# One pipeline of 64 jobs in eight even slots, for two attention layers of a conditioned network

## The chip, the cores and the metric

The kernel runs on one core of a Trainium2 chip. The metric is the device time of one execution in microseconds, taken as the median of several. One further execution is profiled, and all durations below come from it.

## The reference, cut to what matters

```python
# x: (32, 256, 256) fp32, cond: (32, 256). 16 heads of 16 channels.
# layer 0 (rotary attention and gated FFN, modulated RMS norms)
nx = ada_rmsnorm(x, cond)                     # norm * weight * (1 + scale(cond)) + shift(cond)
q, k, v = nx @ wq + bq, nx @ wk + bk, nx @ wv + bv
q, k = rope(q), rope(k)                       # q * cos + rotate_half(q) * sin
x = x + softmax(q k^T / 4) v @ wo + bo
nx = ada_rmsnorm(x, cond)
x = x + (gelu(nx @ w_gate) * (nx @ w_up)) @ w_down      # 256 -> 1024 -> 256
# layer 1 (plain attention, modulated layer norms, no FFN)
h = gamma(cond) * layernorm(x) + beta(cond)
q, k, v = h @ Wq.T + bq, h @ Wk.T + bk, h @ Wv.T + bv
h1 = x + (softmax(q k^T) / 16) v @ Wp.T + bp
out = gamma(cond) * layernorm(h1) + beta(cond) + h1
```

The logits are large (weights are scaled up), so the softmax subtracts each row's maximum, and the products have to be near fp32.

## The kernel before

One job is one of the 32 sequences of 256 tokens in one layer. The first loop runs over the sequences of layer 0 and writes `mid` to HBM, the second runs over those of layer 1. An iteration `i` holds work of several jobs at once: in layer 0 the loads, norm and turn for job `i+2`, the projections of q, k, v for `i+1`, the scores for `i`, the transposed scores, exponentials and PV for `i-1`, output projection and FFN for `i-2`, the end of the down projection for `i-3`.

**Attention.** Heads are taken two at a time, so a job has eight slots. In slot `sl`, TensorE makes the scores of two heads (`scores`, L403) into `s_pair`; VectorE takes the row maxima of all four blocks in one reduction (`maxima`, L759); the next slot's scores wait for it, since there is one `s_pair`. The negated maxima of four slots are turned by TensorE (`max_turn`), copied by ScalarE (`take_m`, L1120) and put by SyncE as a 49th row into the stack (`max_rows`, L1435), so that the transposed scores (`scores_t`, L416) come out with the maximum already subtracted, into `t_pair`. ScalarE takes their exponential (L1073) into `probs`, and after every second slot `pv` (L427) multiplies them with the values; a row of ones gives the sums.

**The stack.** To keep precision with f32r products, q and k are split into a high and a low part (`qk_higher` on ScalarE, `qk_lower` on VectorE, L855), and SyncE copies the parts into 48 partitions a head (`build_stack`, L1428): six DMAs for each half of the heads, half 0 for slots 0 to 3, half 1 for slots 4 to 7. Three stacks stand in a ring.

**Dense products.** `exact` (L353 to L355) makes one fp32 product out of three f32r products of split operands (`wh`, `wl` for weights, `nah`, `nal` and others for activations). Layer 0 has 64 such triples a job (192 matmuls): 12 for q, k and v, 4 for the output, 32 for gate and up, 16 for down. Layer 1 has 16 triples. Three banks `d_bank` go round among all dense uses. A plain fp32 product is used only in the setup and for the bias row (L384): two matmul instructions in the records for each.

**Order.** Each engine has its own program, written out by hand. An iteration of layer 0 has a first part with the eight slots of scores (with one dense piece in most) and a second part without scores: the FFN's gate and up products, gelu, the turns. In layer 1 there is only the first part. SyncE issues all DMAs in one queue, in order, and waits in it: load_x, load_res, the swap of partitions for the rotary embedding (layer 0), build_stack half 0, maxima rows half 0, build_stack half 1, maxima rows half 1, in layer 1 with load_gs and store ahead of them and load_res behind the first maxima rows. POOL takes the root of the variance (a power), the two rotary steps, the bias row's addition and layer 1's final row operations.

**Between the layers** the weights of layer 1 are loaded and split into `wh[0]`, `wl[0]` while the last jobs' FFN is finished.

## Time and profile before

| | |
|---|---|
| median of 3 runs | 2031.01 us (2026.89 to 2040.22) |
| profiled execution, its own time | 2032.76 us |
| its span, first to last instruction | 2030.9 us |
| mean granted TensorE clock | 0.965 |
| TensorE busy | 1832.9 us, 90% |
| VectorE busy | 1472.1 us, 72% |
| ScalarE busy | 1193.3 us, 59% |
| POOL busy | 516.9 us, 25% |
| DMA, share of 16 engines' time | 53.6% (SyncE's queue) |

The span is the part that the trace sees; it is 1.9 us short of the execution's time. Busy shares are averages over a stage with an FFN (to about 1300 us) and one without. The granted clock is told as a share of 2.4 GHz; the chip grants either all of it or half, so a value in between is a mean over time. Matmul ends are modelled with the pipeline's latency, so distances are read from start to start.

### The profile page before, as it was taken

To read this page: it belongs to the slowest core of one execution; us is meant where nothing else is said; L and a number is where in the kernel's file an instruction comes from. 1 tells how busy PE (TensorE), PEld (TensorE's weight loads), DVE (VectorE), ACT (ScalarE), POOL (GpSimd) and SP (SyncE) were. 2 spreads that over 40 slices of the span, in tenths; PEclk is the share of its full clock that TensorE was granted. 3 is DMA by queue.
4 is the path that set the end of the run, shared out by engine and by line. 5 is a ranking of instruction groups with operands and counts; after the bars stand their busy time and mean duration, and the time that the engine had idled before them with its cause. 6 is when DMAs were issued, how large, how long until landed. Compare 5 with 4: busy or idle time off the path is not lost.

```text
span 2030.9 us, 48922 instructions
## 1 busy us (share of the span) xinstructions
PE 1832.9 (90%) x17232; PEld 1493.7 (74%) x17232; DVE 1472.1 (72%) x2701; ACT 1193.3 (59%) x1963; POOL 516.9 (25%) x457
## 2 busy tenths in 40 slices
PE   5689999899999999999999999978999999999995
PEld 4478788788878877887887887876666666666663
DVE  5666767667676767667676766457898888989884
ACT  3345555555555555555555555536767777777773
POOL 4212221221222122112212211101232323333333
PEclk8689999999999999999999999999999999999998
DMA  6554453354344434444543543146878788887872
GB/s 184 84 74 74 78 81 67 67 85 74 69 77 79 71 69 79 80 69 73 85 71 67 81 72 58 43 63 105 139 127 136 126 137 127 136 133 127 135 123 61
DMA packets 168420, 187.25 MB, mean 92 GB/s; under 512 B 20994, under 2 KB 138290, under 8 KB 167636
## 3 DMA queue, kind: packets, MB, share of 16 engines
q1 hardware_dynamic: 168276, 185.06, 53.6%
q8 instruction: 123, 2.02, 0.5%
q14 instruction: 21, 0.17, 0.0%
HBM read 49.60 MB, written 16.84 MB: 33 GB/s over the span
## 4 chain that ended last, share of the span: by engine, by line
PE 61%; issue 15%; DVE 12%; DMA 5%; SPq 3%; POOL 2%; ACT 1%; DVEq 0%; POOLq 0%; ACTq 0%
PE d_bank L353 15%; PE d_bank L354 12%; PE d_bank L355 12%; PE s_pair L403 7%; PE o_bank L427 7%; DVE mx L759 5%; PE d_bank L359 4%; PE t_pair L416 3%; DMA gated<-qk 3%; SPq L1418 2%; DVE qk_hl L855 2%; DMA stack<-qk_hl 1%; POOL rstdb L1317 1%; SPq L1428 1%; ACT qk L1105 1%
## 5 line engine op out<-in xcount | busy, mean ns | idle before, releaser
L759 DVE TENSOR_REDUCE mx<-s_pair 128x4 f32<-128x1024 f32 x512 | 626.7, 1224 | 202.7 <-PE s_pair L403 197.0
L1073 ACT ACTIVATE probs<-t_pair 128x1024 f32<-128x1024 f32 x512 | 524.3, 1024 | 413.3 <-PE t_pair L416 409.1
L403 PE MATMUL s_pair<-stack 48*128 48x256 f32 x2048 | 264.7, 338 | 141.4 <-DVE mx L759 100.2
L403 PEld LDWEIGHTS s_pair<-stack 48*128 48x128 f32 x2048 | 157.4, 190 | 226.6 <-DVE mx L759 120.8
L427 PE MATMUL o_bank<-probs,val 128*17 128x256 f32 x4096 | 277.0, 389 | 17.7 <-ACT oT L1081 17.7
L353 PE MATMUL d_bank<-nbh,wh 128*128 128x256 f32 x992 | 291.5, 294 | 0.7 <-ACT nf L1088 0.7
L354 PE MATMUL d_bank<-nbh,wl 128*128 128x256 f32 x992 | 279.5, 282 | 0.0
L355 PE MATMUL d_bank<-nbl,wh 128*128 128x256 f32 x992 | 279.1, 281 | 0.0
L1317 POOL TENSOR_TENSOR rstdb<-msb,mhalf 128x2 f32<-128x2 f32 x64 | 44.5, 695 | 681.7 <-DVE msb L783 517.4
L416 PE MATMUL t_pair<-stack 49*128 49x256 f32 x2048 | 209.2, 283 | 4.8 <-ACT probs L1073 4.6
L353 PEld LDWEIGHTS d_bank<-nbh,wh 128*128 128x128 f32 x992 | 187.3, 189 | 15.8 <-issue 8.9
L354 PEld LDWEIGHTS d_bank<-nbh,wl 128*128 128x128 f32 x992 | 187.6, 189 | 0.0
L355 PEld LDWEIGHTS d_bank<-nbl,wh 128*128 128x128 f32 x992 | 187.2, 189 | 0.0
L427 PEld LDWEIGHTS o_bank<-probs,val 128*17 128x17 f32 x4096 | 95.6, 98 | 110.0 <-ACT oT L1081 18.6
L869 DVE TENSOR_TENSOR gated<-gated,d_bank 128x512 f32<-128x512 f32 x124 | 85.3, 688 | 120.2 <-PE d_bank L355 99.5
L1317 POOL TENSOR_TENSOR rstda<-msa,mhalf 128x2 f32<-128x2 f32 x64 | 44.8, 699 | 491.0 <-DVE msa L786 274.8
L416 PEld LDWEIGHTS t_pair<-stack 49*128 49x128 f32 x2048 | 161.8, 191 | 8.4 <-ACT probs L1073 5.6
L1140 ACT ACTIVATE hid_h<-gated 128x512 fp32r<-128x512 f32 x128 | 80.4, 628 | 147.0 <-DVE gated L869 147.0
L353 PE MATMUL d_bank<-nah,wh 128*128 128x256 f32 x512 | 159.3, 311 | 0.0
L353 PE MATMUL d_bank<-wh,hid_h 128*128 128x256 f32 x496 | 151.4, 305 | 0.8 <-DVE hid_l L874 0.8
L874 DVE TENSOR_TENSOR hid_l<-gated,hid_h 128x512 fp32r<-128x512 f32 x128 | 88.4, 690 | 82.6 <-ACT hid_h L1140 82.5
L354 PE MATMUL d_bank<-nah,wl 128*128 128x256 f32 x512 | 148.1, 289 | 0.0
(143 smaller groups left out, 4121.8 us busy)
## 6 DMA issues: line engine op xcount, KB each, us to landing
stack<-qk_hl SPq DMA_DIRECT2D x768, 128.0 KB, 4.7
x_in<-in_x SPq DMA_DIRECT2D x32, 256.0 KB, 4.3
qk_sw<-qk SPq DMA_DIRECT2D x128, 64.0 KB, 2.0
gated<-qk SPq DMA_DIRECT2D x128, 64.0 KB, 2.0
x_res<-in_x SPq DMA_DIRECT2D x32, 256.0 KB, 3.0
mid<-x_ffn SPq DMA_DIRECT2D x32, 256.0 KB, 2.3
x_in<-mid SPq DMA_DIRECT2D x32, 256.0 KB, 3.7
x_res<-mid SPq DMA_DIRECT2D x32, 256.0 KB, 3.6
```

The source lines that it names most:

```text
L353: mm(o, ah, bh, start=start and k == 0, stop=False, skip_group_check=True)
L354: mm(o, al, bh, start=False, stop=False, skip_group_check=True)
L355: last = mm(o, ah, bl, start=False, stop=stop and k == n - 1, skip_group_check=True)
L359: return mm(o, a, ident[:, :], start=True, stop=True, is_transpose=True)
L403: last = mm(s_bank[par][:, q * S:(q + 1) * S], stack[p0:p0 + ROWS, r, sl, 0, q * P:(q + 1) * P], stack[p0:p0 + ROWS, r, sl, 1, :], start=T ...
L416: last = mm(t_bank[par][:, k * S:(k + 1) * S], stack[p0:p0 + ROWS + 1, r, sl, 1, k * P:(k + 1) * P], stack[p0:p0 + ROWS + 1, r, sl, 0, :], ...
L427: last = mm(o_bank[32 * j:32 * j + HD + 1, 0:S], val[:, r, k, 4 * g + j, :], probs[:, g % 2, k, j, :], start=k == 0, stop=k == TT - 1, ski ...
L759: V.tensor_reduce(mx[:, half, :, s::HALF].rearrange("p q c -> p c q"), s_pair[:, :, :].rearrange("p c (q k) -> p c q k", q=TT), AX_X, ALU. ...
L869: V.tensor_tensor(gated[:, p % 2, :, :], gated[:, p % 2, :, :], o[:, :].rearrange("p (t n) -> p t n", t=2), ALU.mult).then_inc(n.multed, 1)
L874: V.tensor_tensor(hid_l[:, 2 * p:2 * p + 2, :], gated[:, p % 2, :, :], hid_h[:, 2 * p:2 * p + 2, :].bitcast(F32), ALU.subtract).then_inc(n ...
L1073: A(probs[:, g % 2, :, j:j + 2, :].rearrange("p k j q -> p j k q"), t_pair[:, :, :].rearrange("p c (k q) -> p c k q", k=TT), ACT.Exp, scal ...
L1317: G.tensor_tensor(rstd[which][:, :], ms[which][:, :], mhalf[:, :], ALU.pow).then_inc(done, 1)
```

## The change

Both layers become one sequence of 64 jobs (`JOBS`), run by one loop body whose parts ask which layer a job belongs to (`on`). There is no second part any more: all dense work, the FFN included, is laid into the eight slots. Gate pairs 0 and 1 of job `i-2` stand in slot 7; up 0 and 1, gate 2 and 3, up 2 and 3 and the down projection follow in the slots 0 to 6 of the next iteration. The last quarter of PV and the second half's maxima move into slot 0 of the iteration after. The ring of stacks goes from three to two, values from three to four, `gated` from two to four, and the down projection's sums and the end of layer 1 (`i-3`) come one iteration later. Half 1 of the stack of job `i` is now built at the start of iteration `i`, half 0 of job `i+1` near its end; SyncE's order is new in all. In layer 1 the projections are plain fp32 products (`full`) of `w1` and `nfA` or `at1`, without split operands, and q, k are split straight out of PSUM, 256 columns at a time. The weights of layer 1 have a place of their own and are loaded at the start. Banks are given to uses by a table instead of in turn. The `step` functions below are in this order: TensorE, VectorE, ScalarE (part), SyncE.

```diff
-RING = 3
-FIRST_LOOPED, LAST_LOOPED = 3, 30
-LAST_ITERATION = B + 2
+LAYERS = 2
+JOBS = LAYERS * B
+STACKS = 2
+VALS = 4
+LOOPED = ((4, 28), (36, 60))
+LAST_ITERATION = JOBS + 2
...
+        w1 = sb("w1", [P, WCOLS])
-        qk_sw = sb("qk_sw", [P, 2, S])
+        qk_sw = sb("qk_sw", [P, KT, 2, S])
-        gated = sb("gated", [P, 2, 2, S])
+        gated = sb("gated", [P, PAIRS, 2, S])
...
+        ORDER = ("mB", "U0", "U1", "V0", "G2", "G3", "Q0", "o0", "o1", "V1", "U2", "oT:0", "U3", "q0", "out", "K0", "oT:1", "mA",
+                 "q1", "d0", "Q1", "K1", "d1", "TB", "O0", "V", "TA:1", "TA:0", "G0", "G1", "O1")
...
+            def full(o, pairs):
+
+                last = None
+                for k, (a, b) in enumerate(pairs):
+                    last = mm(o, a, b, start=k == 0, stop=k == len(pairs) - 1, skip_group_check=True)
+                return last
...
+            def project1_qk(i, L, t, q):
+
+                j, name = i + 1, f"{'QK'[q]}{t}"
+                o = bank_of(1, name)
+                if t == 0 and q == 0:
+                    wait(pe, n.affineA, j, 2, 2)
+                wait_bank(pe, i, L, name, 1)
+                c = (2 * t + q) * P
+                full(o[:, 0:S], [(w(w1, k, c, c + P), nfA[:, k, :]) for k in range(KT)]).then_inc(n.qk_made, 1)
...
+            def step(i, m, L, woven=None):
+                for sl in range(SLOTS):
+                    if on(i, L):
+                        scores(i, m % STACKS, sl)
+                    if on(i - 1, L):
+                        scores_t(i - 1, (m - 1) % STACKS, sl)
+                        if sl in (2, 4, 6):
+                            pv(i - 1, (m - 1) % VALS, sl // 2 - 1)
+                    if sl == 0:
+                        if on(i - 2, L):
+                            pv(i - 2, (m - 2) % VALS, 3)
+                        if on(i - 1, L):
+                            max_turn(i, L, i - 1, 1)
+                        if on(i - 3, L, 0):
+                            ffn_in(i, L, i - 3, "U0", wh[2], wl[2], n.up_made)
+                            ffn_in(i, L, i - 3, "U1", wh[2], wl[2], n.up_made)
+                        if on(i + 1, L, 1):
+                            project1_v(i, L, 0)
+                    if sl == 1:
+                        if on(i - 3, L, 0):
+                            ffn_in(i, L, i - 3, "G2", wh[1], wl[1], n.gate_made)
+                            ffn_in(i, L, i - 3, "G3", wh[1], wl[1], n.gate_made)
+                        if on(i + 1, L, 1):
+                            project1_qk(i, L, 0, 0)
+                        if on(i - 2, L):
+                            o_turn(i, L, 0)
+                            o_turn(i, L, 1)
+                    if sl == 2:
+                        if on(i + 1, L, 1):
+                            project1_v(i, L, 1)
+                        if on(i - 3, L, 0):
+                            ffn_in(i, L, i - 3, "U2", wh[2], wl[2], n.up_made)
+                        if on(i - 2, L, 0):
+                            x_turn(i, L, i - 2, "oT", attn, n.o_normed, n.a_turned)
+                        if on(i - 3, L, 0):
+                            ffn_in(i, L, i - 3, "U3", wh[2], wl[2], n.up_made)
+                    if sl == 3:
+                        if on(i + 1, L, 0):
+                            project_qk(i, L, 0)
+                        if on(i - 2, L, 0):
+                            project_out(i, L)
+                        if on(i + 1, L, 1):
+                            project1_qk(i, L, 0, 1)
+                        if on(i - 2, L, 1):
+                            x_turn(i, L, i - 2, "oT", attn, n.o_normed, n.a_turned)
+                    if sl == 4:
+                        if on(i, L):
+                            max_turn(i, L, i, 0)
+                        if on(i + 1, L, 0):
+                            project_qk(i, L, 1)
+                        if on(i - 3, L, 0):
+                            ffn_out(i, L, 0, 0)
+                        if on(i + 1, L, 1):
+                            project1_qk(i, L, 1, 0)
+                    if sl == 5:
+                        if on(i + 1, L, 1):
+                            project1_qk(i, L, 1, 1)
+                        if on(i - 3, L, 0):
+                            ffn_out(i, L, 0, 1)
+                            ffn_out(i, L, 1, 0)
+                        if on(i - 2, L, 0):
+                            x_turn(i, L, i - 2, "TB", xn, n.scaledB, n.turnedB)
+                        if on(i - 2, L, 1):
+                            project1_out(i, L, 0)
+                    if sl == 6:
+                        if on(i - 3, L, 0):
+                            ffn_out(i, L, 1, 1)
+                        if on(i + 1, L, 0):
+                            project_v(i, L)
+                        if on(i + 2, L, 1):
+                            x_turn(i, L, i + 2, "TA", x_in, n.scaledA, n.turnedA)
+                    if sl == 7:
+                        if on(i + 2, L, 0):
+                            x_turn(i, L, i + 2, "TA", x_in, n.scaledA, n.turnedA)
+                        if on(i - 2, L, 0):
+                            ffn_in(i, L, i - 2, "G0", wh[1], wl[1], n.gate_made)
+                            ffn_in(i, L, i - 2, "G1", wh[1], wl[1], n.gate_made)
+                        if on(i - 2, L, 1):
+                            project1_out(i, L, 1)
...
+            def add1_res(j, tt):
+                o = bank_of(1, f"O{tt}")
+                wait(dve, n.out_made, j, 2, tt + 1)
+                if tt == 0:
+                    wait(dve, n.scaledB, j - 1, 2, 2)
+                    wait(dve, n.res_rowed, j, 1, 1)
+                    if isinstance(j, int) and j == B:
+                        wait(dve, n.ffn_copied, B - 1, 1, 1)
+                    else:
+                        wait(dve, n.shifted, j - B - 1, 1, 1)
+                V.tensor_tensor(x_mid[:, tt, :], o[:, 0:D], x_res[:, tt, :], ALU.add).then_inc(n.res_added, 1)
...
+            def qk1_lower(j, t, q):
+
+                o = bank_of(1, f"{'QK'[q]}{t}")
+                c = V_BQK[1] + 2 * t + q
+                wait(dve, n.qk_biased, j, 4, 2 * t + q + 1)
+                V.scalar_tensor_tensor(out=qk_hl[:, t, 3 * q, :], in0=o[:, 0:S], scalar=vec[:, c:c + 1],
+                                       in1=qk_hl[:, t, 1 + q, :].bitcast(F32), op0=ALU.add,
+                                       op1=ALU.subtract).then_inc(n.qk_low, 1)
...
+            def step(i, m, L, woven=None):
+                for sl in range(SLOTS):
+                    if on(i, L):
+                        maxima(i, sl)
+                    if sl == 0:
+                        if on(i + 1, L, 0):
+                            norm_splitA(i + 1)
+                        if on(i, L, 0):
+                            qk_lower(i, 1)
+                        if on(i - 3, L, 0):
+                            gate_up(i - 3, 0)
+                        if on(i - 3, L, 1):
+                            add1_res(i - 3, 1)
+                            sums(i - 3, 1, 1)
+                    if sl == 1:
+                        if on(i - 3, L, 0):
+                            gate_up(i - 3, 1)
+                            hid_lower(i - 3, 0)
+                        if on(i + 2, L, 0):
+                            sums(i + 2, 0, 0)
+                            sums(i + 2, 0, 1)
+                            moments(i + 2, L, 0)
+                        if on(i - 3, L, 1):
+                            moments(i - 3, L, 1)
+                        if on(i + 1, L, 1):
+                            qk1_lower(i + 1, 0, 0)
+                    if sl == 2:
+                        if on(i - 2, L):
+                            norm_o(i - 2, L, 0)
+                            norm_o(i - 2, L, 1)
+                        if on(i - 3, L, 0):
+                            hid_lower(i - 3, 1)
+                            gate_up(i - 3, 2)
+                    if sl == 3:
+                        if on(i - 2, L, 0):
+                            attn_low(i - 2)
+                        if on(i - 3, L, 0):
+                            gate_up(i - 3, 3)
+                            hid_lower(i - 3, 2)
+                        if on(i + 2, L, 0):
+                            scale_x(i + 2, L, 0, x_in, x_in)
+                        if on(i + 2, L, 1):
+                            sums(i + 2, 0, 0)
+                            sums(i + 2, 0, 1)
+                            moments(i + 2, L, 0)
+                    if sl == 4:
+                        if on(i - 2, L, 0):
+                            add_res(i - 2)
+                        if on(i + 1, L, 0):
+                            times_cos(i + 1, 0)
+                        if on(i - 3, L, 0):
+                            hid_lower(i - 3, 3)
+                        if on(i - 2, L, 0):
+                            sums(i - 2, 1, 0)
+                            sums(i - 2, 1, 1)
+                        if on(i + 1, L, 1):
+                            qk1_lower(i + 1, 0, 1)
+                        if on(i - 3, L, 1):
+                            wait(dve, n.finished, i - 3 - B - 1, 1, 1)
+                            wait(dve, n.stored, i - 4, 16, 16)
+                            scale_x(i - 3, L, 1, x_mid, x_ffn)
+                    if sl == 5:
+                        if on(i + 1, L, 1):
+                            qk1_lower(i + 1, 1, 0)
+                        if on(i - 2, L, 0):
+                            moments(i - 2, L, 1)
+                            scale_x(i - 2, L, 1, x_mid, xn)
+                        if on(i + 1, L, 0):
+                            qk_lower(i + 1, 0)
+                        if on(i + 2, L, 1):
+                            scale_x(i + 2, L, 0, x_in, x_in)
+                        if on(i + 1, L, 1):
+                            qk1_lower(i + 1, 1, 1)
+                    if sl == 6:
+                        if on(i - 3, L, 0):
+                            add_ffn(i - 3, 0)
+                        if on(i - 2, L, 0):
+                            norm_splitB(i - 2)
+                        if on(i - 3, L, 0):
+                            add_ffn(i - 3, 1)
+                        if on(i - 2, L, 1):
+                            add1_res(i - 2, 0)
+                            sums(i - 2, 1, 0)
+                    if sl == 7:
+                        if on(i + 1, L, 0):
+                            times_cos(i + 1, 1)
...
+            def qk1_higher(j, t, q):
+
+                o = bank_of(1, f"{'QK'[q]}{t}")
+                c = V_BQK[1] + 2 * t + q
+                wait(act, n.qk_made, j, 4, 2 * t + q + 1)
+                wait(act, n.stack1 if t else n.stack0, j - 1, 96, 96)
+                A(qk_hl[:, t, 1 + q, :], o[:, 0:S], ACT.Identity, bias=vec[:, c:c + 1]).then_inc(n.qk_biased, 1)
...
+            def step(i, m, L, woven=None):
+                for sl in range(SLOTS):
...
+                    if on(i - 1, L):
+                        exps(i - 1, L, sl)
+                        if sl in (2, 4, 6):
+                            take_o(i - 1, sl // 2 - 1)
...
+                    if sl == 1:
+                        if on(i - 3, L, 0):
+                            gelu(i - 3, 2)
+                            gelu(i - 3, 3)
+                            hid_higher(i - 3, 1)
...
+                    if sl == 7:
+                        if on(i + 2, L, 0):
+                            affineA(i + 2, L)
+                        if on(i - 2, L, 0):
+                            gelu(i - 2, 0)
+                            gelu(i - 2, 1)
...
+            def load_res(j, L):
+                wait(sp, n.res_added, j - 1, 2, 2)
+                sp.dma_start(x_res[:, :, :], source(j, L)).then_inc(n.res_loaded, 16)
...
+            def step(i, m, L, woven=None):
+                if on(i + 2, L):
+                    load_x(i + 2, L)
+                if on(i - 3, L, 1):
+                    load_gs(i - 3)
+                if on(i, L):
+                    stack_free(i)
+                if on(i - 2, L):
+                    load_res(i - 2, L)
+                if on(i, L):
+                    build_stack(i, m % STACKS, 1)
+                if on(i - 1, L):
+                    max_rows(i - 1, (m - 1) % STACKS, 1)
+                if on(i + 1, L, 0):
+                    swap(i + 1, 0)
+                if on(i, L):
+                    max_rows(i, m % STACKS, 0)
+                if on(i + 1, L, 0):
+                    swap(i + 1, 1)
+                if on(i + 1, L):
+                    build_stack(i + 1, (m + 1) % STACKS, 0)
+                if on(i - 3, L):
+                    store(i - 3, L)
```
## Rows read from the trace of the kernel before

**Rows 1.** Windows: length, busy of PE, PEld, DVE, ACT, POOL, clock, DMA share, GB/s

```profile
700.00:1300.00 600.00, 563.31 (x5199) 484.12 (x5196) 405.21 (x742) 339.80 (x540) 128.27 (x115) 0.98 0.41 70
838.00:842.00 4.00, 2.40 (x20) 2.27 (x20) 4.00 (x5) 1.64 (x4) 2.78 (x2) 0.91 0.00 0
864.50:870.00 5.50, 5.50 (x37) 5.11 (x34) 3.51 (x10) 2.35 (x3) 0.41 (x1) 0.69 0.15 34
1500.00:1960.00 460.00, 428.93 (x4454) 311.97 (x4453) 411.32 (x757) 331.94 (x575) 154.50 (x138) 1.00 0.81 131
```

**Rows 2.** Timeline of VectorE, maxima: start us, duration us; slot 0's unless named

```profile
150.24 1.22 DVE L759 TENSOR_REDUCE mx<-s_pair 128x4 f32<-128x1024 f32 x1
...
864.50 1.23 DVE L759 TENSOR_REDUCE mx<-s_pair 128x4 f32<-128x1024 f32 x1 [0.22 <-PE s_pair L403]
...
905.74 1.22 DVE L759 TENSOR_REDUCE mx<-s_pair 128x4 f32<-128x1024 f32 x1
...
943.83 1.22 DVE L759 TENSOR_REDUCE mx<-s_pair 128x4 f32<-128x1024 f32 x1
...
1256.72 1.22 DVE L759 TENSOR_REDUCE mx<-s_pair 128x4 f32<-128x1024 f32 x1
...
1349.15 1.23 DVE L759 TENSOR_REDUCE mx<-s_pair 128x4 f32<-128x1024 f32 x1 [3.84 <-PE s_pair L403]
...
1598.58 1.21 DVE L759 TENSOR_REDUCE mx<-s_pair 128x4 f32<-128x1024 f32 x1
...
1627.39 1.22 DVE L759 TENSOR_REDUCE mx<-s_pair 128x4 f32<-128x1024 f32 x1
...
1638.76 1.21 DVE L759 TENSOR_REDUCE mx<-s_pair 128x4 f32<-128x1024 f32 x1
...
1995.87 1.22 DVE L759 TENSOR_REDUCE mx<-s_pair 128x4 f32<-128x1024 f32 x1
```

**Rows 3.** Groups of 700 to 1000 us: busy us, mean ns, idle before it

```profile
L403 PE MATMUL s_pair<-stack 48*128 48x256 f32 x248 | 31.8, 336 | 20.0 <-DVE mx L759 14.2 <-issue 5.8
...
L1135 ACT ACT_TABLE_LOAD x7 | 9.0, 1283 | 1.3 <-PE d_bank L355 1.2
```

**Rows 4.** Timeline, all engines: setup, a slot of layer 0, turns of layer 0

```profile
30.66 1.03 PE L384 MATMUL o_bank<-stage,oT 128*128 128x256 f32 x4
...
803.80 0.50 PE L403 MATMUL s_pair<-stack 48*128 48x256 f32 x4
803.95 0.41 DVE L863 TENSOR_TENSOR x_ffn<-d_bank,x_ffn 128x256 f32<-128x256 f32 x1
...
804.35 1.23 DVE L759 TENSOR_REDUCE mx<-s_pair 128x4 f32<-128x1024 f32 x1
...
804.47 1.06 PE L427 MATMUL o_bank<-probs,val 128*17 128x256 f32 x16
...
805.46 0.39 PE L353 MATMUL d_bank<-wh,nah 128*128 128x256 f32 x1
...
805.80 0.27 PE L355 MATMUL d_bank<-wl,nah 128*128 128x256 f32 x1
...
806.15 0.28 PE L355 MATMUL d_bank<-wl,nah 128*128 128x256 f32 x1
...
813.41 1.03 PE L359 MATMUL d_bank<-ident,oT 128*128 128x128 f32 x8
```

**Rows 5.** Timeline of layer 1: ScalarE's take_m and SyncE's issues after it

```profile
1611.28 0.25 ACT L1120 ACTIVATE mxT<-d_bank 16x128 fp32r<-16x128 f32 x1
1611.56 1.17 SPq L1435 DMA_DIRECT2D stack<-mxT  x2
1613.00 0.40 SPq L1408 DMA_DIRECT2D x_res<-mid  x1
1617.58 3.88 SPq L1428 DMA_DIRECT2D stack<-qk_hl  x6
```

**Rows 6.** DMA issues, the sixth of that half stack: size, us from issue to landing

```profile
stack<-qk_hl SPq DMA_DIRECT2D x1, 128.0 KB, 5.3
```

More of the change, by code:

```diff
@@ L342, in build_program, with looped @@
+        def looped(eng, step, layer):
+            first, last = LOOPED[layer]
+            with eng.Fori(first, last - VALS + 1, VALS) as r:
+                for k in range(VALS):
+                    step(r + k, (first + k) % VALS, layer)
         block = ctx.enter_context(nc.Block())
@@ new lines, in pv @@
+            def pv(j, v, g):
+                wait(pe, n.exped, j, SLOTS, 2 * g + 2)
+                wait(pe, n.o_taken, j, 4, g)
+                if g == 0:
+                    wait(pe, n.v_taken, j, 2, 2)
+                for k in range(TT):
+                    for h in range(4):
+                        last = mm(o_bank[32 * h:32 * h + HD + 1, 0:S], val[:, v, k, 4 * g + h, :],
+                                  probs[:, g % 2, k, h, :], start=k == 0, stop=k == TT - 1, skip_group_check=True)
+                last.then_inc(n.pv_made, 1)
```

1678 lines of the change are left out of this document (654 added, 1024 removed).

## The prediction, made before the changed kernel ran

> **What bounds the kernel now.** I read the windows first [rows 1]. Over 700 to 1300 us (layer 0, with the FFN) TensorE is busy 94%, VectorE 68%; over 1500 to 1960 us (layer 1, attention only) TensorE 93%, VectorE 89%, and the DMA engines have 0.81 of their time taken, twice what layer 0 needs. So layer 0 is TensorE work with holes in it, and layer 1 has three resources near full.
>
> Second, the iterations, timed by each one's first maximum on VectorE [rows 2]. Layer 0 from iteration 3 (150.24) to iteration 31 (1256.72): 1106.5/28 = 39.5 us. They aren't alike: 864.50 to 905.74 is 41.2, 905.74 to 943.83 is 38.1. The windows explain it: just before the long one TensorE is busy only 2.40 of 4.00 us (838 to 842) while VectorE is busy all of them, and in the first 5.5 us of the long one the granted clock is 0.69, a mix of both levels, with TensorE busy without a break. Layer 1: two iterations in 1598.58 to 1638.76, 20.1 us each. The last maximum is at 1995.87, so 34 us of drain follow in the span of 2030.9.
>
> Third, the holes. In 300 us of layer 0 the scores (L403) waited 14.2 us for VectorE's maxima and 5.8 us on issue [rows 3]; one s_pair means that slot h+1 can't start before the maximum of slot h is through. Layer 0 packs its eight slots into some 20 us and runs the FFN after them without scores.
>
> **The change, part by part.**
>
> *Prices* [rows 4]. From the start of the scores to PV 0.67 (the transposed scores lie between), to the maximum 0.55; the maximum 1.23; PV to the next matmul 0.98 (804.47 to 805.46); three split products (f32r, 128x256) from 805.80 to 806.15, so 0.118 each; eight turns of 128 columns 1.03 with the 0.2 us tail of the last, so 0.106 each; an add of 256 columns on VectorE 0.41.
>
> *Layer 0 in even slots.* No matmul goes or comes: 192 split products x 0.118 = 22.7; eight score pairs x 0.67 = 5.4; four PV x 0.98 = 3.9; 20 full turns and two small ones about 2.4; a step of some 0.1 ahead of each of eight slots. Sum 35.2 us. By slots (new order): 4.7, 4.4, 5.0, 3.6, 4.8, 4.0, 4.6, 4.1. The maximum ends 1.8 us into a slot, so it is hidden everywhere. New waits: attn_low (VectorE, slot 3) ahead of the output projection, +0.5; scaledB ahead of TB in slot 5 (rope's cosine, two sums, moments, root on POOL and scaling stand in one VectorE queue), +0.5; second o turn in slot 1, whose bank is freed by gelu of G2: +0.6. That last one comes of table loads: gelu now stands in slots 1 and 7, with exponentials between, four loads an iteration where there are two, each 1.283 us [rows 3], 2.6 us more on ScalarE, which has 43% idle [rows 1]; only the one in slot 1 is on a path. The wait of S(i+1, 0) for the first half of the stack (below) adds 0 to 0.5. I take 37.2 us for 39.5, ends 36.0 (none of the waits) and 39.0 (all twice as long). 29 iterations: 67 us gained, 15 to 102.
>
> By the Trainium skill (ScalarE: Activation LUTs, What ACT_TABLE_LOAD costs) a switch takes about 2.66 us with a drain; the o turn would then wait 1.4 us more and layer 0 gain 40 us less. The row has only the 1.28 us, so the sum stays without it.
>
> *Layer 1's projections in plain fp32.* 48 split products go, 5.7 us; 16 plain ones come. The bias row (L384) is the same operation: two plain products of 128x256, recorded as four instructions, last 1.03 us [rows 4]; with 0.38 us of pipeline in the last that is 0.217 a step, so 0.434 a product and 6.9 us. TensorE pays 1.2 us more, from about 17.4 (the prices above times layer 1's counts: 48 split products, eight score pairs, four PV, 18 turns, the steps between) to 18.6 of the 20.1. VectorE loses nal (0.68) and attn_low (0.68) and splits q,k from PSUM; its load goes from 17.9 (411.32/460 of 20.1) to about 16.5. ScalarE loses two copies. By slots, TensorE has 2.7, 2.4, 2.5, 1.9, 2.7, 2.4, 2.1, 1.5. With 1.8 as the least a slot can take and VectorE's load in slots 2 to 5, that makes 19.6 us. Engines alone would thus win 0.5 us an iteration.
>
> *SyncE's queue in layer 1: the step that decides.* A half stack is six DMAs of 128 KB from qk_hl. Issuing takes 3.88 us, and the sixth, issued 3.3 us after the first, lands 5.3 us later: 8.6 us from first issue to landed [rows 5, 6]. Now the halves start some 10 us apart, each as soon as VectorE has split it. The new SyncE order is load_x, load_gs, stack_free, load_res(i-2), half 1 of job i, maxima rows, maxima rows of job i (half 0), half 0 of job i+1, store. Two of these block what is behind them:
>
> A. Half 0 of job i+1 stands behind the maxima rows of job i, which need slot 4: scores, transposed scores, PV (1.65 us), the turn (0.3), exponential, take_o and take_m on ScalarE (done 2.5 us after the slot's start), two issues of 1.17 [rows 5], so first issue at 3.75. Landed 12.35 us after the start of slot 4, and S(i+1, 0) needs it. Slots 4 to 7 take only 9 to 10 us by their work.
>
> B. Half 1 of job i stands behind load_res(i-2), which waits for add1_res(i-3, 1), the first thing on VectorE after slot 0's maximum: 0.55 + 1.23 + 0.41 = 2.2; load_res takes 0.40 to issue and 256 KB go ahead in the DMA queue, about 0.35 more. Landed 2.75 + 8.6 + 0.35 = 11.7 us after the start of slot 0; slots 0 to 3 take 9.9.
>
> TensorE stops in order at both places, so the iteration is A + B = 24.1 us; I take 24.3 for the rows of maxima that land behind half 1 and are wanted by slot 4. Bounds: 22.8 (half a stack 0.65 us faster each time) and 26. Layer 1 goes from 20.1 to 24.3: over 27 iterations 113 us lost. In layer 0 the same chain has slots twice as long: half 0 is split 9.55 us after slot 4 starts (swap, rope on POOL, scaling, split), landed at 18.2, and slots 4 to 7 take 18.0 to 18.2 with their waits: just in time, the 0 to 0.5 above.
>
> *Seam and ends.* Now 92 us pass from the first maximum of iteration 31 (1256.72) to that of the next job (1349.15), where a steady one needs 39.5, and the FFN of the last jobs is in them [rows 2]. As one pipeline there is no drain between the layers and no weight split: iterations 32 to 34 carry both layers, about 36 each. At the start the FFN's weights come later but its first work also stands an iteration later: S(0) at 48, three ramp iterations of 28.5 (their rope and stack chain), S(3) at 134 instead of 150. The drain is 36 (34 now, one iteration's lag more).
>
> *Sum, as a span:* 134 + 29 x 37.2 (1079) + 108 + one iteration of 24.3 + 27 x 24.3 (656) + 20 for the last, which builds no stack, + 36 = 2057 us. The profiled execution has a span of 2030.9 and a time of 2032.8, the median of the runs is 2031.0, so the offset is -0 to 2: **2058 us**, 1.3% over the median. "Within 1%" is about what a measurement of this kernel can't tell from no change.
>
> **The rivals.**
>
> *No chain in SyncE (15%).* Half stacks land early enough, as if SyncE had free order. For it: layer 1 now never waits for a stack. Against: half 1 lands at 1626.2 and slot 4's scores come 0.55 before the maximum at 1627.39 [rows 2, 5, 6], so there is already less than a microsecond to spare with nothing blocking. Layer 1 at 19.6: 28 x 4.7 = 132 less, 1926 us, 5% faster.
>
> *Chain, but layer 0 gains all (19%).* Layer 0 at 36.0 and layer 1 at 23.5, ramp 10 us shorter: 2058 - 35 - 22 - 10 = 1991 us, 2% faster. The point from which the sign turns: layer 1's iteration under 23.3 with layer 0 at 37.2.
>
> *The clock falls in layer 1's waits (14%).* TensorE would work 18.6 of 24.3 us, with two waits of about 2.3. The 838 to 842 stretch shows that 60% over 4 us goes before half of the next 5.5 us at the low level, and it cost 3.1 us there [rows 1, 2]. In layer 1 most of that would hide in the waits, but slot 4's part of A wouldn't: 1.5 us an iteration more, 2100 us. The Trainium skill (TensorE: Matmul & The Clock Gate, HAM oscillation) warns of just this, bursts with idle between them that start each burst at half rate.
>
> *Layer 0's own chain binds (7%).* If the split of half 0 comes 2 us later (POOL's rope steps take 1.3 to 1.5 us and share VectorE's time), layer 0 is at 39.2 and nothing is won there: 2116 us.
>
> **How the numbers follow.** The forecast with its own spread (layer 0 36.7 to 37.7, layer 1 23.8 to 24.9) is 2030 to 2085 and has 45%: 17 within 1% (up to 2051), 28 slower. No chain: 15, all faster. Chain with full gain: 14 faster, 5 same. Clock and layer 0 chain: 21, all slower. Faster 0.29, same 0.22, slower 0.49. The range from 1975 to 2110 leaves out the no-chain case and the end of the last rival, 20% in all.
>
> **What would show it.** SyncE's wait ahead of load_res in layer 1 ends with VectorE's add of 256 columns, some 2.2 us after slot 0's scores; TensorE's scores of slots 0 and 4 wait for DMA stack<-qk_hl by about 2 us each; layer 1's iteration is 24 us with VectorE below 75%. Layer 0's scores wait no longer for the maximum, its iteration is 37 us and its clock 1.00. Plain projections appear at 0.217 a step. The seam between iterations 31 and 36 has no hole. The prediction is wrong if layer 1's iterations are below 23 us (then a half stack lands faster than 8.6, or the two blocks overlap where I add them), or if layer 0 stays above 38.

## The result and the profile after

The changed kernel takes **2180.5 us** (median of four runs, 2179.4 to 2180.9); the kernel before, run beside it, 2034.2 (2026.9 to 2040.2). The ratio is 1.072, 95% interval 1.068 to 1.076: slower, by far more than the 2058 us forecast, and above the end of the range, 2110.

The page of the kernel after: the span, the engines' busy time, the granted clock in 40 slices, the chain that ended last.

```profile
span 2178.3 us, 47827 instructions
PE 1921.8 (88%) x16720; PEld 1497.2 (69%) x16720; DVE 1480.6 (68%) x2733; ACT 1263.3 (58%) x1964; POOL 525.6 (24%) x457
...
PEclk8689999999999999999999999999999999999998
...
PE 44%; issue 15%; DMA 13%; SPq 10%; ACT 8%; DVE 7%; POOL 2%; ACTq 0%; DVEq 0%; POOLq 0%
```

DMA and SyncE's queue hold 23% of the chain. The timeline of VectorE in the kernel after, the maxima of slot 0 that open iterations 3, 31, 32, 35, 36 and 63, and the last maximum of all (start, duration, idle before and what ended it):

```profile
147.03 1.23 DVE L675 TENSOR_REDUCE mx<-s_pair 128x4 f32<-128x1024 f32 x1 [2.40 <-PE s_pair L334]
...
1275.15 1.23 DVE L675 TENSOR_REDUCE mx<-s_pair 128x4 f32<-128x1024 f32 x1 [2.65 <-PE s_pair L334]
1324.64 1.23 DVE L675 TENSOR_REDUCE mx<-s_pair 128x4 f32<-128x1024 f32 x1 [3.15 <-PE s_pair L334]
...
1457.89 1.23 DVE L675 TENSOR_REDUCE mx<-s_pair 128x4 f32<-128x1024 f32 x1 [0.76 <-PE s_pair L334]
1481.34 1.23 DVE L675 TENSOR_REDUCE mx<-s_pair 128x4 f32<-128x1024 f32 x1 [2.99 <-PE s_pair L334]
...
2126.84 1.23 DVE L675 TENSOR_REDUCE mx<-s_pair 128x4 f32<-128x1024 f32 x1 [2.79 <-PE s_pair L334]
...
2144.98 1.21 DVE L675 TENSOR_REDUCE mx<-s_pair 128x4 f32<-128x1024 f32 x1
```

These stamps cut the span as the prediction's sum does (S(i) is the start of the first maximum of iteration i):

| stretch | measured us | forecast | miss |
|---|---|---|---|
| to S(3) | 147.0 | 134 | +13 |
| 28 iterations of layer 0, to S(31) | 1128.1 (40.3 each) | 28 x 37.2 = 1041.6 | +86.5 |
| iteration 31 | 49.5 | 37.2 | +12.3 |
| seam, 32 to 34 | 133.3 | 108 | +25.3 |
| iteration 35 | 23.4 | 24.3 | -0.9 |
| 27 iterations of layer 1, to S(63) | 645.5 (23.9 each) | 656 | -10.5 |
| last iteration and drain | 51.5 | 56 | -4.5 |

The misses add to 121 us, the distance from 2057 to 2178.3. Against the kernel before [rows 2], layer 0 lost 0.8 us an iteration (39.5 then) and layer 1 3.8 (20.1 then). Of the 147 us of span lost, layer 1 has 104, the stretch from S(31) to S(36) 25 (206 us for 181) and layer 0 22; the start gave back 3.

Windows of the kernel after, over layer 0, two seam iterations, layer 1, and two pieces inside (length, busy of PE, PEld, DVE, ACT, POOL, clock, DMA share, GB/s):

```profile
430.00:1193.00 763.00, 709.85 (x6509) 603.52 (x6507) 539.19 (x950) 475.11 (x725) 186.24 (x153) 0.98 0.40 74
1324.64:1420.43 95.79, 79.09 (x664) 64.96 (x660) 48.13 (x95) 49.41 (x75) 7.43 (x8) 0.96 0.29 50
1500.00:2080.00 580.00, 515.22 (x4310) 336.38 (x4308) 421.31 (x820) 341.96 (x557) 154.19 (x144) 0.93 0.62 111
1067.00:1070.00 3.00, 3.00 (x24) 1.91 (x17) 1.95 (x4) 1.40 (x3) 0.00 (x0) 0.53 0.67 130
1791.95:1794.90 2.95, 2.95 (x28) 1.94 (x29) 1.99 (x3) 1.55 (x3) 0.00 (x0) 0.76 0.24 88
```

Layer 1 now has a clock of 0.93 where it had 1.00, and the DMA engines 0.62 of their time for 0.81 [rows 1]: no engine is fuller than before, so something waits.

**Layer 1** in the timeline of the kernel after: one iteration from slot 0 to slot 4 to the next slot 0's issue.

```profile
1791.95 0.51 PE L334 MATMUL s_pair<-stack 48*128 48x256 f32 x4 [2.15 <-DMA stack<-qk_hl]
...
1794.23 0.37 SPq L1288 DMA_DIRECT2D x_res<-mid  x1
1794.71 3.81 SPq L1314 DMA_DIRECT2D stack<-qk_hl  x6
...
1803.68 0.50 PE L334 MATMUL s_pair<-stack 48*128 48x256 f32 x4
...
1805.68 0.47 DVE L795 SCALAR_TENSOR_TENSOR qk_hl<-d_bank,vec,qk_hl 128x256 fp32r<-128x256 f32 x1
1805.76 0.25 ACT L1053 ACTIVATE mxT<-d_bank 16x128 fp32r<-16x128 f32 x1
1806.04 1.03 SPq L1321 DMA_DIRECT2D stack<-mxT  x2
...
1807.20 3.88 SPq L1314 DMA_DIRECT2D stack<-qk_hl  x6
```

Chain A is there as forecast. The maxima rows of slot 4 go ahead of half 0, whose first issue comes 3.5 us after the slot's scores; the next iteration's scores wait for that half and start at 1815.85, 12.17 us after 1803.68 (forecast 12.35). The other way, 1791.95 to 1803.68, is 11.73 us (forecast 11.7), but slot 4 does not wait there: half 1 had landed at 1803.03. The clock of 0.76 behind the wait has stretched the work of slots 0 to 3 to that length.

**Layer 0.** What TensorE waited for over 430 to 1193 us in the kernel after (us in total, times, longest):

```profile
PE d_bank L296 <- DVE xn L713: 26.4, 19, 1.7
PE s_pair L334 <- issue: 9.4, 4, 2.7
PE d_bank L283 <- DVE hid_l L815: 7.8, 9, 1.4
PE d_bank L296 <- ACT gated L1072: 5.4, 19, 0.4
PE d_bank L283 <- DVE atl L756: 3.0, 19, 0.2
```

In 19 iterations that is 2.7 us each. Two of the five are VectorE operations that had become slower. The groups of the kernel after in that window (busy, mean ns, idle before):

```profile
L815 DVE TENSOR_TENSOR hid_l<-gated,hid_h 128x512 fp32r<-128x512 f32 x76 | 71.6, 942 | 0.0
L713 DVE TENSOR_SCALAR xn<-x_mid,rstdb 128x256 f32<-128x256 f32 x38 | 25.6, 714 | 15.5 <-POOL rstdb L1194 15.5
```

The same two of the kernel before:

```profile
L874 DVE TENSOR_TENSOR hid_l<-gated,hid_h 128x512 fp32r<-128x512 f32 x76 | 52.5, 690 | 48.3 <-ACT hid_h L1140 48.3
L796 DVE TENSOR_SCALAR xn<-x_mid,rstdb 128x256 f32<-128x256 f32 x40 | 12.1, 346 | 0.0
```

And in the timeline of the kernel after: POOL beside VectorE's low part, then POOL behind the scale of the next iteration, then POOL just ahead of a scale:

```profile
937.47 1.80 POOL L1205 TENSOR_TENSOR qk_sw<-qk_sw,rope 128x512 f32<-128x512 f32 x1 [12.02 <-DMA qk_sw<-qk]
938.03 1.78 DVE L815 TENSOR_TENSOR hid_l<-gated,hid_h 128x512 fp32r<-128x512 f32 x1
...
980.89 0.62 DVE L713 TENSOR_SCALAR xn<-x_mid,rstdb 128x256 f32<-128x256 f32 x2 [0.81 <-POOL rstdb L1194]
981.64 0.65 PE L296 MATMUL d_bank<-ident,xn 128*128 128x128 f32 x4 [0.65 <-DVE xn L713]
981.68 1.56 POOL L1205 TENSOR_TENSOR qk_sw<-qk_sw,rope 128x512 f32<-128x512 f32 x1 [0.82 <-DMA qk_sw<-qk]
...
1063.43 1.26 POOL L1205 TENSOR_TENSOR qk_sw<-qk_sw,rope 128x512 f32<-128x512 f32 x1
1063.50 1.61 DVE L713 TENSOR_SCALAR xn<-x_mid,rstdb 128x256 f32<-128x256 f32 x2 [0.82 <-POOL rstdb L1194]
```

GpSimd's rope multiply starts when the swapped rows land. When it covers the fourth low part of the hidden rows, that takes 1.78 us for 0.69. When it begins 0.07 us ahead of the second norm's two scales (12 of 19 iterations) or between them (2), the pair takes 1.6 us for 0.62, and the turn of xn waits 1.65 us for 0.65. Some of these waits bring the low clock, as in 1067 to 1070, where slot 6 took 6.2 us for 4.7.

### The profile page after: what moved, and what is told of

It reads as the page before. It is cut to its first block, busy times and chain, and to the rows that moved or that the text cites. A ratio compares the mean times of both kernels' runs of the same rounds, so it can differ in the third digit from the quotient of the medians.

```text
span 2178.3 us, 47827 instructions
## 1 busy us (share of the span) xinstructions
PE 1921.8 (88%) x16720; PEld 1497.2 (69%) x16720; DVE 1480.6 (68%) x2733; ACT 1263.3 (58%) x1964; POOL 525.6 (24%) x457
## 4 chain that ended last, share of the span: by engine, by line
PE 44%; issue 15%; DMA 13%; SPq 10%; ACT 8%; DVE 7%; POOL 2%; ACTq 0%; DVEq 0%; POOLq 0%
DMA stack<-qk_hl 9%; PE o_bank L358 7%; PE s_pair L334 6%; PE d_bank L283 6%; PE d_bank L292 6%; SPq L1314 5%; PE d_bank L296 5%; PE d_bank L285 5%; PE d_bank L284 5%; PE t_pair L347 3%; SPq L1301 3%; DMA qk_sw<-qk 3%; ACT probs L978 2%; DVE hid_l L815 2%; SPq L1321 1%
## 5 line engine op out<-in xcount | busy, mean ns | idle before, releaser
L283 PE MATMUL d_bank<-nbh,wh 128*128 128x256 f32 x1024 | 306.2, 299 | 2.5 <-ACT nfA L1001 2.2
L284 PE MATMUL d_bank<-nbh,wl 128*128 128x256 f32 x1024 | 291.0, 284 | 0.0
L285 PE MATMUL d_bank<-nbl,wh 128*128 128x256 f32 x1024 | 290.7, 284 | 0.0
L358 PE MATMUL o_bank<-probs,val 128*17 128x256 f32 x4096 | 287.1, 400 | 0.1
L284 PEld LDWEIGHTS d_bank<-nbh,wl 128*128 128x128 f32 x1024 | 197.0, 192 | 0.1
L1205 POOL TENSOR_TENSOR qk_sw<-qk_sw,rope 128x512 f32<-128x512 f32 x64 | 95.8, 1497 | 380.6 <-DMA qk_sw<-qk 380.6
L1209 POOL TENSOR_TENSOR qk<-qk,qk_sw 128x512 f32<-128x512 f32 x64 | 91.5, 1429 | 262.7 <-DVE qk L782 260.8
L284 PE MATMUL d_bank<-wh,hid_l 128*128 128x256 f32 x512 | 147.2, 287 | 0.0
L285 PE MATMUL d_bank<-wl,hid_h 128*128 128x256 f32 x512 | 146.8, 287 | 0.0
L292 PE MATMUL d_bank<-nfA,w 128*128 128x256 f32 x512 | 144.6, 406 | 0.0
```

Of the source, the lines that this page charges most:

```text
L283: mm(o, ah, bh, start=start and k == 0, stop=False, skip_group_check=True)
L284: mm(o, al, bh, start=False, stop=False, skip_group_check=True)
L285: last = mm(o, ah, bl, start=False, stop=stop and k == len(pairs) - 1, skip_group_check=True)
L292: last = mm(o, a, b, start=k == 0, stop=k == len(pairs) - 1, skip_group_check=True)
L358: last = mm(o_bank[32 * h:32 * h + HD + 1, 0:S], val[:, v, k, 4 * g + h, :], probs[:, g % 2, k, h, :], start=k == 0, stop=k == TT - 1, ski ...
L1205: G.tensor_tensor(qk_sw[:, t, :, :], qk_sw[:, t, :, :], rope[:, 1:2, :].broadcast_to([P, 2, S]), ALU.mult).then_inc(n.sins, 1)
```

## The experiments

e1 to e8 ran once each. The six kernels that share this layer 0 (the kernel after and e1 to e5) took 40.0 to 40.5 us an iteration there, so a difference of less than 0.5 us an iteration of layer 0, some 13 us in all, can't be read from one run.

**Layer 1: the order of SyncE's queue.** The theory was the prediction's: half stacks that can't be issued set the 23.9 us. e1 builds half 0 of the next job ahead of the maxima rows.

```diff
+                if on(i + 1, L, 1):
+                    stack_half_free(i + 1)
+                    build_stack(i + 1, (m + 1) % STACKS, 0)
                 if on(i, L):
                     max_rows(i, m % STACKS, 0)
```

> Theory, SyncE's chain: in layer 1 the first issue of half 0 moves from 3.5 us after slot 4's scores (1807.20, behind two issues of maxima rows) to about 2.5 us (its split ends at 1806.15), so the 12.2 us from slot 4's start to the next iteration's scores become 11.1, layer 1's iteration 22.9 for 23.9 us and the whole 28 us less: 2150. Rival, engines and the plain fp32 products set the iteration: 2180, unchanged.

2130.2 us: 50 us off, more than the theory gave. The timeline of e1 shows why, with the chain still there:

```profile
1801.44 0.50 PE L334 MATMUL s_pair<-stack 48*128 48x256 f32 x4 [0.85 <-DMA stack<-qk_hl]
1803.12 0.47 DVE L795 SCALAR_TENSOR_TENSOR qk_hl<-d_bank,vec,qk_hl 128x256 fp32r<-128x256 f32 x1
...
1803.63 3.89 SPq L1318 DMA_DIRECT2D stack<-qk_hl  x6
```

Half 0 now goes as soon as it is split, 2.2 us after slot 4's scores instead of 3.5. The iteration is 21.94 us, and both ways wait for DMA, some 0.8 us each, at a clock of 1.00. So 1.3 us came from the queue, and 0.7 from slots 0 to 3, which no longer run at the low level.

e2 also makes and splits K0 a slot or two earlier (its product in slot 2 instead of 3, V1's in slot 3); e3 adds the residual's load behind half 1.

```diff
                     if sl == 2:
-                        project1_v(i, L, 1)
+                        project1_qk(i, L, 0, 1)
                     if sl == 3:
-                        project1_qk(i, L, 0, 1)
+                        project1_v(i, L, 1)
@@ e3
-                    load_res(i - 2, L)
                     build_stack(i, m % STACKS, 1, True)
+                    load_res(i - 2, L)
```

> As the one before, and in layer 1 the first k product is made and split in slot 2 (the second v product goes to slot 3), so half 0 can be issued in slot 3, some 5 us earlier than in the changed kernel. Theory, chain: slot 0's wait for the stack (2.1 us) goes, the clock stays up in slots 0 to 2, and what is left is half B: slot 4 waits for half 1 at 11.3 us after slot 0 behind load_res. Iteration 11.3 + 10.1 = 21.4 us, whole 2110. Rival, engines: 23.5 us or more, whole above 2165.

> The same, and in layer 1 load_res stands behind half 1, so that neither half waits for other work. Theory, chain: no DMA wait is left, the granted clock is 1.00, iteration 19.6 to 20.3 us, whole 2070 to 2085. Rival, engines and plain fp32: the iteration stays above 22 us. A third, the DMA engines' own time (16.3 us an iteration) with landings made longer by crowding: 21 us.

2129.9 and 2139.6 us: nothing gained over e1, and both missed what was expected (2110, and 2070 to 2085). In layer 1 both take 22.2 us an iteration; the 9 us of e3 lie in layer 0 (40.5 for 40.0), which it does not touch. The waits of TensorE over 1600 to 2080 us, first of e1:

```profile
PE s_pair L334 <- DMA stack<-qk_hl: 33.7, 42, 1.2
```

then of e3:

```profile
PE d_bank L292 <- DVE xn L747: 29.6, 22, 1.4
PE d_bank L292 <- DVE qk_hl L795: 8.9, 21, 0.5
```

The wait for DMA is gone, and one for the normalised o (L747 in norm_o) has its place: K0's product stands in bank 1, where o1 was turned a slot before. A bank wait, not the transfers.

e5 exchanges two banks on top of e3.

```diff
-             ("K0", 1, 1, n.qk_low, 4, 2), ("V1", 2, 1, n.v_taken, 2, 2),
+             ("K0", 2, 1, n.qk_low, 4, 2), ("V1", 1, 1, n.v_taken, 2, 2),
```

> Layer 1 alone is changed: the order of e3_both_halves_free (both halves of the stack early, the residual's load behind half 1) with two of the three turn banks exchanged, K0's product in bank 2 and V1's in bank 1. Theory: in e2 and e3 the wait on DMA is gone and 22.1 us of iteration are left only because K0's product, now in slot 2, stands behind the normalisation of o1 in the same bank 1 (TensorE waits 1.34 us there in each iteration, 0.42 more before K1 in bank 1 again). With the banks exchanged the iteration is 22.1 - 1.34 - 0.42 = 20.35 us, 27 x 1.75 = 47 us less than e3, so 2092 us. Rival (the split of half 0 and its transfers still set the pace and TensorE would wait for them instead): the iteration stays over 21.5 us and the time over 2120.

2082.7 us, iterations of 20.68. The 0.42 us wait stayed (it is O0's product behind Q1's low half, both in bank 0, and not K1's), the 1.34 went, and S(31) to S(36) got 11 us shorter than in e3. Over 1500 to 1900 us of e5:

```profile
1500.00:1900.00 400.00, 390.43 (x3455) 254.16 (x3454) 338.35 (x661) 272.17 (x445) 126.15 (x118) 1.00 0.74 127
```

TensorE is busy 98% at full clock, where it was busy 93% before [rows 1]. So with its waits gone layer 1 is bound by TensorE's work and still 0.6 us an iteration longer than the 20.1 before. How much of that is plain fp32 no run here separates. e4 asks from the other side whether the plain products set the iteration: it leaves out the second of each projection's two, so its output is wrong.

```diff
             def full(o, pairs):
...
-                for k, (a, b) in enumerate(pairs):
-                    last = mm(o, a, b, start=k == 0, stop=k == len(pairs) - 1, skip_group_check=True)
+                for k, (a, b) in enumerate(pairs[:1]):
+                    last = mm(o, a, b, start=True, stop=True, skip_group_check=True)
```

> Every projection of layer 1 leaves out the second of its two plain fp32 products (the second half of the contraction), so TensorE has 16 x 0.217 = 3.5 us less an iteration; all waits and DMAs stay. Theory, chain: the iteration goes from 23.9 to 23.3 to 23.7, as half 1 then lands at 11.3 us where slots 0 to 3 took 11.7; whole 2165 to 2180. Rival, plain fp32 is what costs: 20.5 us an iteration and 2085.

2176.7 us, iterations of 23.85. The 3.5 us saved in each became waiting and low clock: over 1600 to 2080 us of e4 the granted clock is 0.87 for 0.93, the wait for O0's bank 21.9 us for 8.3, and the wait for the stack

```profile
PE s_pair L334 <- DMA stack<-qk_hl: 66.6, 27, 3.3
```

for 44.1 in the kernel after. In 20 iterations that makes 1.9 us each of waiting and 1.5 of clock. The arithmetic was not what bound layer 1.

**Layer 0: GpSimd beside VectorE.** e6 holds GpSimd's second rope multiply back until the scale is through; e8 shrinks the rope's multiply and sum on GpSimd to one column, which leaves the rotation unfinished; it is a bound for all that GpSimd's rope costs, the contention and its own time in POOL's queue together.

```diff
@@ e6
                 if on(i + 1, L, 0):
+                    if on(i - 2, L, 0):
+                        wait(pool, n.scaledB, i - 2, 2, 2)
                     rope_sum(i + 1, 1)
@@ e8
-                G.tensor_tensor(qk_sw[:, t, :, :], qk_sw[:, t, :, :], rope[:, 1:2, :]...
+                G.tensor_tensor(qk_sw[:, t, :, 0:1], qk_sw[:, t, :, 0:1], rope[:, 1:2, 0:1]...
...
```

> Layer 0 alone is changed: GpSimd's second rope multiply waits until VectorE's second LayerNorm scale is through. Theory (the two engines slow each other: VectorE's scale takes 1.61 us beside the multiply and 0.62 alone, and TensorE waits for it): the wait ahead of the turn of xn falls from a mean of 1.4 us to 0.65, some clock falls in slot 6 go with it, the mean iteration of layer 0 falls from 40.3 by 0.8 to 1.5 us, the time by 22 to 42 us, to about 2150. Rival (the wait is made of the chain's other links, and the multiply collides with something else when it is later, or holds up the rope's sum): the iteration stays within 0.4 us of 40.3 and the time within 10 us of 2180.

> GpSimd's rope multiply and rope sum of layer 0 work on one column instead of 256, which leaves the rotation unfinished; every semaphore stays. It is the bound of what contention between GpSimd and VectorE costs. Theory: VectorE's scale takes 0.62 us and the fourth low part of the hidden rows 0.69 in every iteration, the waits for them fall to 0.65 and to none, and all iterations but those at a loop's turn come out near 37.9 us, the mean near 38.6: 28 x 1.7 = 48 us less, 2132 us. Rival (other waits of the same size come in their place, the bank turns above all): the mean stays over 39.5 and the time over 2155.

e6: 2148.1 us, layer 0 at 39.08; e8: 2117.2, 38.12. Of e6 over 430 to 1193 us:

```profile
PE d_bank L296 <- DVE xn L713: 13.0, 20, 0.7
...
PE d_bank L283 <- DVE hid_l L815: 7.8, 10, 1.2
```

The first wait halved and the second stayed, as it should. e8's gain is larger than forecast: its good iterations are 37.1 us where the kernel after's are 37.9, because slot 5 takes 4.46 us for 5.20; the 0.65 us wait for xn is gone there. GpSimd's rope cost the kernel up to 63 us in all, 7 of them ahead of S(3) (139.7 for 147.0). Only part of that is listed as waits of TensorE (26.4 + 7.8 us in 19 of 28 iterations, for 4.5 + 0.5 in e8).

**The loop's turn.** e7 gives layer 0's loop a body of eight iterations.

```diff
-            with eng.Fori(first, last - VALS + 1, VALS) as r:
-                for k in range(VALS):
+            turn = VALS * (2 if layer == 0 else 1)
+            with eng.Fori(first, last - turn + 1, turn) as r:
+                for k in range(turn):
```

> Layer 0's loop has a body of eight iterations instead of four, so it turns three times instead of six; the work is the same. Theory (each turn costs the engines the 2.2 us that TensorE waits there for no engine, and a cold clock of one slot behind it, about 2 us): three turns less, 9 to 13 us less, 2168 to 2171 us, and the long iterations come every eighth iteration. Rival (the long iteration has another cause with the same period, the four buffers of the values): they still come every fourth, and the time stays at 2180.

2183.9 us: no gain, though there are fewer turns. TensorE's waits on issue are at 510.93 and 832.78 only, for five in the kernel after. But S(3) came at 152.7 (147.0), and over 430 to 1193 us the waits for xn and hid_l grew to 28.3 and 9.6 us (26.4 and 7.8). Layer 0 came out at 40.2 us an iteration, within the spread between runs. The late start isn't the longer body's: e11, which has the same, is at S(3) at 146.9.

**Together.** e9 is e5 and e6; e10 also holds GpSimd's first multiply until the fourth low part of the hidden rows is through; e11 adds e7's body.

```diff
                 if on(i + 1, L, 0):
+                    if on(i - 3, L, 0):
+                        wait(pool, n.h_low, i - 3, 4, 4)
                     rope_sum(i + 1, 0)
```

> The layer 1 of e5_k0_other_bank and the layer 0 of e6_pool_after_scale together. The two faults lie in different layers, so their gains should add: 2082.75 - (2180.5 - 2148.1 = 32.4) = 2050 us, from 2045 to 2056. Rival (one gain hides part of the other, as at the seam, which both change): over 2060.

> As e9, and GpSimd's first rope multiply too is held back in layer 0 until VectorE's fourth low part of the hidden rows is through. Theory: that operation takes 0.69 us instead of 1.78 in all iterations, TensorE's wait for it (7.8 us in 19 iterations) goes with some clock falls, the mean iteration of layer 0 falls from 39.1 to 38.4-38.7 us, the time by 11 to 20 us below e9, to 2030-2039. Rival (GpSimd is now late with its sum, and VectorE's low part of Q and K in slot 5 or the second LayerNorm's root waits for it): no shorter than e9 by 5 us, or longer.

> e10 with the body of eight iterations of e7 in layer 0. In e7 three turns of six went, but the waits beside slowed operations grew by as much as was saved (the alignment with GpSimd that follows a turn's stall lasts for some iterations). Without those the saving should stay: 3 x (2.4 us of the turn's wait + about 1 us of low clock) = 7 to 10 us, less some 4 us for a longer start as in e7: 2024 to 2032 us, a ratio to before of 0.997 to 1.000. Rival (the first passage through a body, which took e7 4 us longer to its first maxima, costs what the turns save): 2030 to 2037.

| | us | ratio to before, 95% | layer 0 | layer 1 |
|---|---|---|---|---|
| e9 | 2047.4 | 1.0086 (1.0054 to 1.0118) | 39.17 | 20.69 |
| e10 | 2031.9 | 1.0004 (0.9973 to 1.0036) | 38.61 | 20.68 |
| e11 | 2025.7 | 0.9981 (0.9953 to 1.0010) | 38.22 | 20.68 |

The gains add: e9 came 3 us under its forecast, e10 within its own. In e10 over 430 to 1193 us the two operations are back at their old times, but a third one is now slowed, the small one that squares the second norm's mean (msb), ahead of the root:

```profile
L815 DVE TENSOR_TENSOR hid_l<-gated,hid_h 128x512 fp32r<-128x512 f32 x79 | 54.0, 683 | 0.0
L713 DVE TENSOR_SCALAR xn<-x_mid,rstdb 128x256 f32<-128x256 f32 x40 | 12.3, 350 | 16.3 <-POOL rstdb L1194 16.3
L701 DVE TENSOR_TENSOR msb<-mvb 128x2 f32<-128x2 f32 x20 | 12.6, 632 | 0.7
```

It took 161 ns in the kernel after. GpSimd's rope sum, held back with its multiply, now stands beside it, and the turn of xn still waits 0.7 us an iteration (14.1 us in 20). The cast and the low part of nah and nal (L723, L725) are slowed in e10 as in the kernel after, at 1.0 us each for the 0.42 and 0.69 of the kernel before; TensorE doesn't wait for them. e8's 38.12 bounds what is left of all this at 0.5 us an iteration.

The longer body of e11 leaves two turns inside the loop for five, and its profiled layer 0 is 0.4 us an iteration shorter than e10's. The runs don't prove that gain: the two intervals overlap. The mended pipeline draws level with the kernel before, and none of these runs shows it ahead.

## Why the prediction missed

The sign and layer 1's length were right. The size was not: the sum failed in its term for layer 0, 37.2 us an iteration for 40.3 (86.5 us in 28), at the seam (12.3 and 25.3 us) and at the start (13). Its own sign of being wrong, layer 0 above 38, came true.

- **SyncE's queue in layer 1: chain A right, chain B right in length only by luck.** The iteration is 23.9 us for 24.3 and chain A 12.17 for 12.35, with the wait at slot 0 as forecast (44.1 us in 21 times over 480 us). Chain B, added as a second block, was 11.7 us for another reason, and the wait forecast for slot 4 didn't show. In e1, at full clock, slot 4 does wait for half 1, and slots 0 to 3 last 11.0 us in the mean (10.3 to 11.5); the low clock made up the rest. The rival on the clock was therefore half in the forecast case, some 0.7 us an iteration. Of the 104 us that layer 1 lost, e5 gives back 87 (iterations of 20.68).
- **Plain fp32: the step right, layer 1's work too low.** At full clock four recorded steps last 1.03 to 1.13 us, as in [rows 4]. But the forecast of 19.6 us for layer 1 without the chain was 1.1 too low against e5: the engines alone don't win there.
- **Layer 0 in even slots: the term that failed.** 37.2 us forecast, 40.3 measured, in three parts (36.7 + 2.7 + 0.8). The *work* was 35.2 in the sum and is 36.7: an iteration of e8 of 37.14 us with 0.29 and 0.16 us of waits in it. By slots such an iteration takes 4.7, 5.1, 5.2, 4.1, 4.7, 4.5, 4.7, 4.1 us, where the forecast had 4.7, 4.4, 5.0, 3.6, 4.8, 4.0, 4.6, 4.1. The first split product behind other matmuls takes 0.20 to 0.23 instead of 0.12, and the scores behind a split one start 0.21 after it. Spread over the slots, the FFN makes that passage some ten times an iteration, where I had 0.1 a slot. The *waits* are 2.7 us for 2.0: 1.4 at TB (the turn of xn) for 0.5, attn_low's 0.16 for 0.5, the o1 turn's 0.28 for 0.6, and 0.4 for hid_l and 0.5 at the loop's turns, which I had not counted; the wait for the half stack, 0 to 0.5, didn't come. The *clock* was forecast at 1.00 and is 0.98, which over 40 us of nearly unbroken work is the last 0.8. GpSimd's part of the 3.1 us is at most 2.2 (e8's 38.12): the larger part, but 0.9 would have been missed without it.
- **What stood behind that.** I had read the kernel before as TensorE with holes from VectorE's maxima and took the removal of these as gain. It was: no wait for a maximum is left. But the long iterations of the kernel before, which I put down to the hole at 838 to 842, begin at the loop's turn (timeline of the kernel before):

```profile
863.96 0.50 PE L403 MATMUL s_pair<-stack 48*128 48x256 f32 x4 [1.86 <-issue]
```

 Such a wait stands there every third iteration, as often as the loop turns, and the low clock that [rows 1] show for 864.5 to 870 begins at 865.2, right behind it; the hole at 838 to 842 has a low stretch of its own, from 841.3. The turn stayed. Even slots also moved VectorE's low parts and scale onto the times when swapped rows land and GpSimd multiplies. I priced each operation from rows in which the two engines did not meet. The kernel before has rows in which they do, over 430 to 1193 us:

```profile
L806 DVE CAST nbh<-nf 128x512 fp32r<-128x512 f32 x20 | 20.6, 1030 | 13.6 <-ACT nf L1088 13.6
```

 The same cast for nah, with GpSimd idle, takes 420 ns there. The rival "layer 0's own chain binds" named GpSimd's time and that it shares VectorE's, but only as a late split at 39.2 us and 7%; VectorE's operations taking 2.6 times as long ahead of TensorE's turns was not in it.
- **Table loads.** Four loads an iteration cost what the row said. The Trainium skill (ScalarE: Activation LUTs, What ACT_TABLE_LOAD costs) adds a drain of about 1.38 us to each switch, which would have put 1.4 us more on the o turn. That turn waits 0.28 us (5.4 in 19), and a load that starts at 1074.81 and lasts 1.28 us is followed by its gelu at 1076.10, so here the trace doesn't show the drain, and leaving it out was right.
- **Seam: failed.** Iterations 31 to 33 take 49.5, 47.9 and 47.9 us for 36 to 37; 34 takes 37.5. TensorE is busy 39.5 of 47.9, and 5.2 of the 8.4 idle are three waits; five smaller ones make up the rest. The waits over 1324.6 to 1420.5 us of the kernel after, two iterations:

```profile
PE d_bank L283 <- DVE qk_hl L795: 4.2, 2, 2.1
PE d_bank L283 <- DVE atl L756: 3.6, 2, 1.8
PE d_bank L296 <- DVE qk_hl L795: 2.6, 2, 1.3
```

 d1's product stands behind K1 in bank 1, the first o turn behind Q0 in bank 2, and attn_low waits its turn on VectorE. I summed both layers' work and gave no bank a user of the other layer. The seam from S(31) to S(36) is 206 us; the kernel before needed 181 with a drain in it. One pipeline through both layers cost time there. e5's bank exchange took it to 196 us and e4's missing products to 201; a seam without these conflicts was not tried.
- **Start.** S(3) at 147.0 for 134. e8 is there at 139.7, so GpSimd's rope has up to 7 of the 13 us; the rest I didn't follow up.

## What to carry to other kernels

Price an operation by who runs beside it in the new order, not only by its row: look where the transfers land that release the other engine. Holding one operation back can push it onto the next, as e10 shows. When work is moved in a pipeline, write out for each PSUM bank who had it last, at the seam between two phases too. And read a queue that works in order from each of its waits: 1.3 us in the wrong place cost 50 us here, about a third of it through the clock behind the wait.

## What was new about the hardware

GpSimd and VectorE slow each other in SBUF, and in the kernel after it is decided by the operands and by who begins first. Where a rope operation of GpSimd had begun first and covered at least half of the other, VectorE's operations with all tiles in SBUF were long every time: a scale of 256 columns 1.34 us for 0.34 (22 cases), the low part of 512 columns of hidden rows 1.78 for 0.68 (24), the product with the cosine 1.81 for 0.68 (4). Where VectorE had begun first it kept its 0.68 (24 cosine products, 4 low parts), and GpSimd's multiply took 1.80 for 1.29 when another such operation of VectorE followed. What reads PSUM kept its time beside GpSimd: the maxima 1.23, layer 1's low parts 0.47 and normalised o 0.42. So did the second norm's statistics, which read one tile in SBUF (L690, two in a row, 0.74).

A loop's turn stops TensorE for 1.7 to 3.7 us in these kernels, as often as it turns.
